# A decoder layer on one core: another order of the projection units within a cross-attention batch

### Which function is being tuned?

```python
# x (16, 56, 256), cond = ctx_2048 (16, 1500, 256), mask (16, 56, 1500), 16 heads of 16
q = _w8a8_linear(x, wq, bq).reshape(B, N, H, D).transpose(0, 2, 1, 3)
k = (cond @ wk.T + bk).reshape(B, L, H, D).transpose(0, 2, 1, 3)
v = (cond @ wv.T + bv).reshape(B, L, H, D).transpose(0, 2, 1, 3)
scores = jnp.einsum('bhnd,bhld->bhnl', q, k) * inv_sqrt_d + mask[:, None]
attn = jax.nn.softmax(scores, axis=-1)
o = jnp.einsum('bhnl,bhld->bhnd', attn, v)
return _w8a8_linear(o.transpose(0, 2, 1, 3).reshape(B, N, C), wo, bo)
```

### Which lines change?

One table is reordered. X(1,1) moves from the second slot of duo 0 to the third, X(2,1) from duo 0 to the head of duo 1, V(0) from duo 0 to duo 1, and V(1) from duo 1 to duo 2. The number of units and the work of each are the same. Banks follow from the order in the table. The first batch's own projection (FIRST) keeps its order.

```diff
 UNITS = [
-    ([("X", 0, 0), ("X", 0, 1)], [("X", 1, 0), ("X", 1, 1)], [("X", 2, 0), ("V", 0, 0), ("X", 2, 1)]),
-    ([("K", 0, 0)], [("K", 0, 1)], [("K", 0, 2), ("V", 1, 0)]),
-    ([("V", 2, 0)], [("V", 3, 0)], [("V", 4, 0)]),
+    ([("X", 0, 0), ("X", 0, 1)], [("X", 1, 0)], [("X", 1, 1), ("X", 2, 0)]),
+    ([("X", 2, 1), ("K", 0, 0)], [("K", 0, 1)], [("K", 0, 2), ("V", 0, 0)]),
+    ([("V", 1, 0), ("V", 2, 0)], [("V", 3, 0)], [("V", 4, 0)]),
     ([("K", 1, 0)], [("K", 1, 1)], [("K", 1, 2), ("V", 5, 0)]),
 ]
 DUOS = len(UNITS)
 UNITS_R = [(a, b, c + [("R", d, 0)]) for d, (a, b, c) in enumerate(UNITS)]
```

### What did one profiled run look like?

One profiled execution on the slowest core, in us unless ns is written; L12 is line 12 of the kernel. 1 busy time (PEld: TensorE's weight loads), 2 busy tenths in 40 slices (PEclk: granted clock), 3 DMA queues, 4 the chain that ended last, 5 costly groups with the idle time before them and its releaser, 6 DMA issues. The chain is left out here.

```text
span 919.7 us, 19297 instructions
## 1 busy us (share of the span) xinstructions
PE 808.7 (88%) x7771; PEld 678.9 (74%) x7771; DVE 569.7 (62%) x1090; ACT 554.9 (60%) x945; POOL 71.9 (8%) x84
## 2 busy tenths in 40 slices
PE   4955689997999899989999999999999999986885
PEld 3533478786878787878787878787888778875673
DVE  3695476555665566656656665666666655675676
ACT  2603157766576757676767676767676766654333
POOL 1021000000000000000000000000000000025563
PEclk8975789999999999999999999999999999988898
DMA  6009576766676767676766667676757575464051
GB/s 180 17 0 265 140 157 157 170 164 137 159 159 165 156 159 159 167 158 159 159 169 154 178 141 184 137 181 135 188 137 183 135 180 101 102 151 133 21 161 41
DMA packets 70279, 133.34 MB, mean 145 GB/s; under 512 B 24112, under 2 KB 53464, under 8 KB 70104
## 3 DMA queue, kind: packets, MB, share of 16 engines
q1 hardware_dynamic: 66016, 123.39, 56.4%
q0 software_dynamic: 2048, 7.34, 2.9%
q10 hardware_dynamic: 2128, 1.38, 0.5%
HBM read 52.59 MB, written 5.57 MB: 63 GB/s over the span
## 5 line engine op out<-in xcount | busy, mean ns | idle before, releaser
L1296 ACT ACTIVATE probsT<-ps_T 125x448 f32<-125x448 f32 x376 | 191.5, 544 | 156.3 <-PE ps_T L1168 156.2
L1398 DVE CUSTOM_DVE_ANT_0 scores<-ps_scores,mask_sb 112x1500 f32<-112x1500 f32 x128 | 219.8, 1717 | 72.2 <-PE ps_scores L1146 65.5
L1168 PE MATMUL ps_T<-ident,scores 112*128 112x112 f32 (+1 forms) x1536 | 194.9, 263 | 13.3 <-ACT probsT L1296 12.4
L1168 PEld LDWEIGHTS ps_T<-ident,scores 112*128 112x128 f32 (+1 forms) x1536 | 173.1, 146 | 40.1 <-ACT probsT L1296 20.8
L1284 ACT ACTIVATE scores<-scores,shift 112x1500 f32<-112x1500 f32 x128 | 197.3, 1542 | 3.2 <-issue 2.1
L1126 PE MATMUL ps_proj<-room,wkvT 128*128 128x500 f32 x576 | 160.1, 415 | 4.7 <-DVE room L1381 3.3
L1134 PE MATMUL ps_proj<-wkvT,room 128*125 128x256 f32 x1152 | 158.7, 287 | 5.6 <-DVE v_sb L1376 5.5
L1134 PEld LDWEIGHTS ps_proj<-wkvT,room 128*125 128x125 f32 x1152 | 145.3, 187 | 14.4 <-DVE v_sb L1376 5.7
L1385 DVE SCALAR_TENSOR_TENSOR room<-ps_proj,xbk,room 128x500 fp32r<-128x500 f32 x96 | 70.8, 738 | 104.6 <-ACT room L1279 104.4
L1126 PEld LDWEIGHTS ps_proj<-room,wkvT 128*128 128x128 f32 x576 | 105.3, 196 | 27.1 <-issue 5.2
L1146 PE MATMUL ps_scores<-k_stack,q_stack 96*112 96x500 f32 x384 | 117.5, 414 | 5.8 <-DVE shift L1398 5.8
(11 more groups left out here) (257 smaller groups left out, 581.7 us busy)
## 6 DMA issues: line engine op xcount, KB each, us to landing
k_stack<-room SPq DMA_DIRECT2D x384, 187.5 KB, 4.0
ctx_rows<-in_ctx SPq DMA_DIRECT2D x48, 500.0 KB
mask_sb<-in_mask_BxSxS_ff SPq DMA_DIRECT2D x32, 328.1 KB
q_stack<-q_hi SPq DMA_DIRECT2D x32, 112.0 KB, 5.4
q_hi<-k_stack SPq DMA_DIRECT2D x4, 448.0 KB, 3.8
q_lo<-k_stack SPq DMA_DIRECT2D x4, 448.0 KB, 4.0
q_stack<-q_lo SPq DMA_DIRECT2D x16, 112.0 KB, 5.4
x_sb<-in_x SPq DMA_DIRECT2D x1, 896.0 KB, 6.6
```

Of the source, the lines that this page charges most:

```text
L1168: last = nc.tensor.transpose(ps_T[0:wide, (TB * t + k) % 2, j * PN:(j + 1) * PN], scores[:, t % 2, key:key + wide], keep["ident"][0:PN, 0:PN])
L1296: nc.scalar.activation(probsT[:, t % 2, k * TC:(k + 1) * TC], ps_T[0:LT, (TB * t + k) % 2, 0:TC * PN].rearrange("p (j n) -> p j n", j=TC), ...
L1398: nc.vector.tensor_tensor_reduce(out=split(scores[:, t % 2], NC), in0=ps_scores[0:PN, :, 0:LC], in1=split(mask_sb[:, a], NC), scale=-1.0, ...
```

### How fast was the old version?

| what | value |
| --- | --- |
| time, median of 3 runs | 920.69 us (919.91 to 922.24) |
| profiled execution: its own time, span | 921.39 us, 919.7 us |
| PE busy (TensorE matmuls) | 808.7 us, 88% |
| PEld busy (weight loads) | 678.9 us, 74% |
| DVE busy (VectorE) | 569.7 us, 62% |
| ACT busy (ScalarE) | 554.9 us, 60% |
| mean granted TensorE clock | 0.946 |
| PE busy in the span, tenths of 40 slices | 4955689997999899989999999999999999986885 |

### What happened to the run time?

The kernel now needs 5.8% more time.

The changed kernel takes 975.94 us (median of 10 runs, 967.9 to 980.46), the kernel before 921.46 us in the same comparison: 1.058 times as long, with a 95% interval of 1.055 to 1.062. The forecast was 929 us.

What follows compares the result with a forecast made beforehand. The prediction took TensorE to bound the kernel in the 15 batches that project the next context. It summed 920.7 + 8 (result-unit batches) + 0.5 to 929 us, 8 times in 10 between 922.5 and 933.5 us.

Steps and rivals of the forecast that it cites:

- The result unit R(0), at the end of duo 0 in 7 batches, finds its PSUM bank full: R(0) waits 1.4 us for the bank of X(1,1), emptied late; net 1.1 to 1.2 us in 7 batches, 8 us.
- Of the two bank waits of context transposes in a batch, that of X(2,0) stays and that of X(2,1) goes: On TensorE, the 1.21 us wait in front of X(2,0) stays; the 0.20 us in front of X(2,1) is saved.
- The value units, four of them in duo 2, keep TensorE's pace: Duo 2 asks nothing of ScalarE and only copies of VectorE, so it stays at TensorE's pace.
- The batches without result units lose 0.2 to 0.4 us and save 0.3 us, about 0 each: In 8 batches, late emptying delays head pair 2's third transpose 0.2 to 0.4 us, against 0.3 us saved: about 0.
- TensorE stands idle for "little more than" the waits of context transposes for a PSUM bank: In the 15 context-projecting batches, TensorE's idle time is little more than these waits, some 1.4 us a batch.

### Why was the prediction wrong?

The kernel took 975.94 us against 921.46 us, 54.5 us more; the forecast was 929 us, at most 933.5. **The main cause is that the new order made the 12 transfers that stack the keys of the first channel half land later, behind context transfers that keep only a third of the DMA engines busy.** Both channel halves write their keys to one buffer, so the first key unit of the second half, K(1,0) at the head of duo 3, can be copied out only when this stacking has landed. ScalarE's copy waits for it 4.8 to 5.8 us in seven of the eight batches without result units (1.3 to 4.5 us before), TensorE waits behind the copy, up to 4.6 us, and its granted clock falls to 0.50. With each context chunk fetched by two transfers over more DMA engines, the table unchanged, the wait was gone and the kernel took 918.49 us: over 57 us less. With a quarter of the context fetched it took 918.18 us.

The traces show the collision directly, in the semaphore updates by which transfers tell that they have landed. The table counts from the start of the stacking, in the seven batches without result units behind the first, and says when the last context chunk landed and when the stacking had (a minus: ahead of its start):

| kernel | last context chunk landed, us | stacking landed, us |
| --- | --- | --- |
| before | 4.2 to 6.2 | 13.0 to 16.3 |
| changed | 7.2 to 10.5 | 18.0 to 19.7 |
| before, X(2,1) alone moved | 5.6 to 7.5 | 14.5 to 18.0 |
| changed, a quarter of the context | -5.2 to -4.4 | 12.6 to 14.1 |
| changed, each chunk in two transfers | -3.0 to -1.5 | 12.6 to 14.2 |

The changed kernel has six batches with result units that fetch context, and there the first chunk was issued earlier, 13.3 to 16.8 us ahead of the stacking against 10.6 to 11.6 us in the seven. In five of the six the last chunk landed before the stacking began, and in none did K(1,0) wait for it.

- **The result unit R(0), at the end of duo 0 in 7 batches, finds its PSUM bank full: right.** It takes the bank of the context transpose X(1,1), which ScalarE now empties behind an exponential. The forecast was a new wait of 1.4 us in 7 batches. The trace has 1.35 to 1.36 us in all 7, 9.5 us in all.
- **Of the two bank waits of context transposes in a batch, that of X(2,0) stays and that of X(2,1) goes: right.** 1.21 us became 1.05 us, and the second is gone; the sum fell from 21.3 to 15.8 us.
- **The value units, four of them in duo 2, keep TensorE's pace: right.** The idle time ahead of the value matmuls stayed at 5.7 us (5.6 before).
- **The batches without result units lose 0.2 to 0.4 us and save 0.3 us, about 0 each: the failed step.** The 0.35 us is there (the third transpose of head pair 2), but eight batches at "about 0" left out duo 3, where seven of them wait 3.6 to 4.6 us each. The forecast followed the units through their PSUM banks and through ScalarE and VectorE, and never asked when the transfers that the same units release would be issued and what they would meet. X(2,1), moved later, frees the last context buffer later; the value unit V(0), moved from ahead of the stacking to behind it, lets the stacking start sooner. In one such batch the first and the last context chunk were issued 12.45 and 10.75 us ahead of the stacking before, 11.18 and 8.91 us after. The last chunk landed 4.6 us into the stacking before and 7.6 us into it after. The profile before held the hint. TensorE's waits from 80 to 790 us had, beside the 21.3 us that the forecast quoted, this line:

```profile
PE ps_T L1168 <- ACT probsT L1296: 9.9, 6, 3.3
```

These 9.9 us for probability copies, in 6 places, were this wait at its smaller size, so its slack was already used up.

- **TensorE stands idle for "little more than" the waits of context transposes for a PSUM bank: wrong for the same reason.** Beside those 21.3 us stood the 9.9 us.
- **A term missing from the sum, in the result unit's part too: the clock.** The forecast priced waits at their length, 1.1 to 1.2 us net for each of 7 batches, 8 us. But TensorE's busy time grew by 23.9 us for the same matmuls, nearly as much as its idle time. After a 3.6 us wait in duo 3 a group of key matmuls took 2.85 us instead of 1.6, and R(0) behind its wait took 3.25 us instead of 1.78. From R(0) to the first key unit it was 6.5 us for 3.5 us, in 5 of the 7 batches: 15 us in all. The granted clock is 0.50 to 0.52 in these stretches, the lower level of 1.2 GHz, and 1.00 a few us later.

How much each part weighs: with only a quarter of the context fetched in both kernels, so that little of the stacking wait is left in either from the second batch on (under 1.4 us), the new order costs 12.2 us (918.18 against 906.02 us). That is the part the forecast reckoned at 8 us. The remaining 42 us of the 54.5 hang on the stacking wait, its clock and what the two do to each other. Added up from the rows of the changed kernel's one profiled execution, the parts lie closer together: duo 3 has 17.5 us more waits and 12 us more slow work than before, the result unit 9.5 us of waits and 15 us of slow work, against some 9.5 us saved at the other context and value units. These can't be split cleanly: when X(1,1) alone was put back ahead of duo 0's value matmuls, which removes the result unit's wait, 19 us were won (956.76 us), while the stacking wait spread to two further batches and slow stretches still followed in 3 of 7. With X(2,1) alone moved, the kernel took 935.93 us, 1.2% more than the kernel before.

Two things were not tried: a second key buffer, which would take K(1,0)'s need for the stacking away altogether, and the split context transfers in the old order.

**The engines behind it.** The context tile has 125 partitions. The Trainium skill, in "DMA: Bandwidth & Descriptors", section "Why a DMA increments its semaphore by 16 and not by 1", says that a transfer uses the largest number of engines up to 16 that divides its slowest dimension on both sides. By that rule 125 partitions go over 5 of 16 engines, by estimate a share of 0.31. The trace agrees: the share is 0.30 to 0.36 while context alone is moving, at 89 to 126 GB/s, and each chunk raises its semaphore five times at its end. By the same rule 112 partitions use 16 engines and 13 use 13. The trace with that split agrees too: 29 updates for a chunk's two transfers, beside one at the issue, and a share of 0.91 to 1.03 at 230 to 291 GB/s.

### What carries over to other kernels?

Before a reordering is priced, list the transfers that each moved piece of work releases or waits for, and look at when the transfers ahead of them will have landed, from the first of the group on. A wait that already stands in the waits table, however short, has no slack left and grows with every delay behind it; here 9.9 us of such waits became 30.3 us. Price a new stall of a busy TensorE with the slow stretch that may follow it, not by its length alone. Where the DMA share sits at a constant third while one kind of transfer runs, try to split that transfer before tuning anything around it; here that took back more than the whole loss.

### What did the runs show of the hardware?

- TensorE's granted clock fell to the lower level in part of the cases of short waits. In the changed kernel R(0)'s wait of 1.35 us came behind another of 1.05 us with four transposes (0.65 us) between, and R(0) then ran at half speed (3.25 us) in 5 of 7 batches and at full speed (1.79 us) in the other two. With a quarter of the context traffic the same two waits brought a slow stretch in 4 of 7. With X(1,1) put back, only the wait of 1.20 to 1.21 us in front of those four transposes was left, and a slow stretch still followed in 3 of 7. In the kernel before, where a value unit stands between the same wait and R(0), R(0) ran at full speed in all 7 (1.78 or 1.79 us). Also in the kernel before, single waits of 1.26, 1.39 and 1.81 us in duo 3 were followed by full speed (the four transposes behind them took 0.61 us), one of 1.77 us was not (0.99 us).
- Transfers that kept a third of the DMA engines busy delayed those issued behind them: the 12 stacking transfers, 9.7 to 10.5 us of issuing, had landed after 12.6 to 14.2 us when the context had landed ahead of them, and after 18.0 to 19.7 us when its last chunk landed 7.2 to 10.5 us behind their start. In the nine microseconds ahead of them the DMA share was 0.30 to 0.36.
- Moving the context transfers behind the first stacking removed two thirds of one wait (44.0 to 14.9 us) and made a new one of 40.0 us: 24 us slower in all than the changed kernel, with the same bytes in either order.
